# A layer norm turned to nodes on partitions and joined with the table that follows it

## The edit

A tile of 128 nodes is turned by TensorE so that nodes lie on partitions: the two halves of the sums and the 8 denominators. VectorE takes the reciprocal of 8 denominators per node and scales the sums; GpSimd adds `x`, which is loaded as rows again with the bias row added; VectorE takes the moments with its statistics instructions; ScalarE normalizes; TensorE turns the tile back; ScalarE copies it twice (`x1T`, `hT`). The table matmuls and the bias addition of the tile follow at once in the same block, in unrolled stages with leads. The spreading of `dinv` comes after the last tile. The bias that ScalarE added to `hT` in an earlier block is gone. The weights of layers 2 to 5 are loaded after the rows of `x`. All eleven old stage functions of the layer norm block are removed with the block.

```diff
-        with nc.Block() as block:
...
-                pipelined(pe, [(4, denominators), (2, mean), (1, variance)], JT, 2)
...
-                pipelined(pool, [(3, total), (0, normal)], JT, 2)
...
-                pipelined(act, [(2, square), (1, deviation), (0, keep)], JT, 2)
...
-                pipelined(dve, [(5, inverse), (4, part), (2, centre), (0, rooted)], JT, 2)
...
+        def staggered(stages):
+            most = max(lead for lead, _ in stages)
+            for n in range(-most, TT):
+                for lead, stage in stages:
+                    if 0 <= n + lead < TT:
+                        stage(n + lead)
...
 (sync)
+                load_x(sp, 1)
+                sp.dma_start(W_all[:, 0:HALVES, :], W_rows[:, 0:HALVES, :]).then_inc(gw_in, 16)
+                for to, v in ((b_rows, b), (be_rows, be)):
+                    sp.dma_start(to, v.rearrange("(a l) n -> a (l n)", a=1).to_broadcast([P, L * D])).then_inc(gw_in, 16)
+                for g in range(2, XG - 2):
+                    load_x(sp, g)
+                load_x(sp, XG - 1)
+                sp.wait_ge(ln_z, 4)
+                load_x(sp, XG - 2)
...
 (gpsimd)
+                        def biased(t):
+                            if t % 4 == 0:
+                                pool.wait_ge(x_in(t // 4), 16 * KT + (16 if t else 32))
+                            nc.gpsimd.tensor_tensor(x_row(t), x_row(t), rowbias[:, 0, :], ALU.add).then_inc(ln_xb, 1)
+                        def total(t):
+                            z = ring_b[:, t % RING, :]
+                            pool.wait_ge(ln_xb, t + 1)
+                            pool.wait_ge(ln_part, t + 1)
+                            nc.gpsimd.tensor_tensor(z, z, x_row(t), ALU.add).then_inc(ln_z, 1)
+                        nc.gpsimd.memset(x1T[:, :, TT * P:NP], 0.0)
+                        staggered([(2, biased), (0, total)])
+                        pool.wait_ge(ln_T, TT)
                         nc.gpsimd.memset(acc[:], 0.0).then_inc(acc_zero, UG)
...
 (tensor)
+                def turn(t):
+                    if t >= 2:
+                        pe.wait_ge(ln_part, t - 1)
+                    for a in range(HALVES):
+                        nc.tensor.transpose(ps[t % 2][:, a * P:a * P + P], acc[:, a, tcols(t)], ident[:])
+                    nc.tensor.transpose(ps[t % 2][:, D:D + H], den[:, tcols(t)], ident[0:H, 0:H]).then_inc(ln_T, 1)
+                def back(t):
+                    pe.wait_ge(ln_norm, t + 1)
+                    if t >= 2:
+                        pe.wait_ge(ln_out, t - 1)
+                    for a in range(HALVES):
+                        last = nc.tensor.transpose(ps[2 + t % 2][:, a * P:a * P + P], fifths[:, t % RING, a * P:a * P + P],
+                                                   ident[:])
+                    last.then_inc(ln_back, 1)
+                def first_tables(t):
+                    pe.wait_ge(ln_out, t + 1)
+                    if t == 0:
+                        pe.wait_ge(gw_in, 64 + 48)
+                    if t >= RING:
+                        pe.wait_ge(t_row, of(t - RING))
+                    for a in range(HALVES):
+                        last = nc.tensor.matmul(ps[RING + t % RING][:, 0:D], hT[:, a, tcols(t)],
+                                                W_all[:, a, :], start=(a == 0), stop=(a == HALVES - 1))
+                    last.then_inc(t_mm, 1)
+                staggered([(6, turn), (1, back), (0, first_tables)])
+                pe.wait_ge(t_row, of(TT - 1))
 (then the dinv matmuls of L967 to L974, moved here)
...
 (scalar)
+                def deviation(t):
+                    act.wait_ge(ln_var, t + 1)
+                    nc.scalar.activation(ln_sds[:, t:t + 1], ln_mv[:, t, 1:2], ACT.Sqrt, bias=eps[:]).then_inc(ln_sd, 1)
+                def normal(t):
+                    act.wait_ge(ln_rs, t + 1)
+                    if t >= RING:
+                        act.wait_ge(ln_back, t - RING + 1)
+                    nc.scalar.activation(fifths[:, t % RING, :], ring_b[:, t % RING, :], ACT.Identity,
+                                         scale=ln_rss[:, t:t + 1], bias=ln_shift[:, t:t + 1]).then_inc(ln_norm, 1)
+                def features(t):
+                    act.wait_ge(ln_back, t + 1)
+                    got = ps[2 + t % 2][:, 0:D].rearrange("p (a n) -> p a n", a=HALVES)
+                    nc.scalar.copy(x1T[:, :, tcols(t)], got)
+                    nc.scalar.copy(hT[:, :, tcols(t)], got).then_inc(ln_out, 1)
+                staggered([(3, deviation), (1, features), (2, normal)])
...
 (vector)
+                def rows(l, t):
+                    dve.wait_ge(t_mm, of(l * TT + t))
+                    dve.wait_ge(rows_moved[t % SLOTS], slot_stores(l, t % SLOTS) + 16 * (t // SLOTS))
+                    nc.vector.tensor_tensor(t_rows[:, t % SLOTS, :], ps[t % RING if l else RING + t % RING][:, 0:D],
+                                            b_all[:, l, :], ALU.add).then_inc(t_row, 1)
+                def inverse(t):
+                    dve.wait_ge(ln_T, t + 1)
+                    nc.vector.reciprocal(ln_rden[:, t, :], ps[t % 2][:, D:D + H]).then_inc(ln_rd, 1)
+                def part(t):
+                    dve.wait_ge(ln_rd, t + 1)
+                    if t >= RING:
+                        dve.wait_ge(ln_norm, t - RING + 1)
+                    nc.vector.tensor_tensor(ring_b[:, t % RING, :].rearrange("p (h c) -> p h c", h=H),
+                                            ps[t % 2][:, 0:D].rearrange("p (h c) -> p h c", h=H),
+                                            ln_rden[:, t, :].unsqueeze(2).to_broadcast([P, H, C]),
+                                            ALU.mult).then_inc(ln_part, 1)
+                def moments_1(t):
+                    dve.wait_ge(ln_z, t + 1)
+                    nc.vector.bn_stats(ln_stats[:, t % 16, :], ring_b[:, t % RING, :]).then_inc(ln_st, 1)
+                def variance_1(t):
+                    dve.wait_ge(ln_st, t + 1)
+                    nc.vector.bn_aggr(ln_mv[:, t, :], ln_stats[:, t % 16:t % 16 + 1, :]).then_inc(ln_var, 1)
+                def scale_1(t):
+                    dve.wait_ge(ln_sd, t + 1)
+                    link(nc.vector.reciprocal(ln_rss[:, t:t + 1], ln_sds[:, t:t + 1]))
+                    nc.vector.scalar_tensor_tensor(ln_shift[:, t:t + 1], ln_mv[:, t, 0:1], -1.0, ln_rss[:, t:t + 1],
+                                                   ALU.mult, ALU.mult).then_inc(ln_rs, 1)
...
+                staggered([(6, inverse), (5, part), (4, moments_1), (4, variance_1), (3, scale_1), (0, first_rows)])
+                dve.wait_ge(bc_copy, CG)
```

More of the change, by code:

```diff
@@ L52 @@
 UG = -(-N // (4 * P))
+XG = -(-TT // 4)
 S_RING = 8
@@ L240, in program @@
         bc_mm, bc_copy = sem("bc_mm"), sem("bc_copy")
-        ln_rden, ln_den, ln_part, ln_z, ln_mean, ln_d, ln_sq, ln_var, ln_sd, ln_rs, ln_out = [
-            ring_sem(n, 2) for n in ("ln_rden", "ln_den", "ln_part", "ln_z", "ln_mean", "ln_d", "ln_sq", "ln_var",
-                                     "ln_sd", "ln_rs", "ln_out")]
+        ln_T, ln_rd, ln_part, ln_xb, ln_z, ln_st, ln_var, ln_sd, ln_rs, ln_norm, ln_back, ln_out = [
+            sem(n) for n in ("ln_T", "ln_rd", "ln_part", "ln_xb", "ln_z", "ln_st", "ln_var", "ln_sd", "ln_rs",
+                             "ln_norm", "ln_back", "ln_out")]
         lw_in = sem("lw_in")
@@ L696, in _ @@
             def _(act):
-                for a in range(HALVES):
-                    col = PCOL["bias"] + a
-                    nc.scalar.activation(hT[:, a, :], hT[:, a, :], ACT.Identity, bias=prm[:, col:col + 1])
                 act.wait_ge(deg_done, 1)
@@ L710, in _ @@
                 nc.gpsimd.memset(dinv_b[:, 0:NP], 1e-16)
+                nc.gpsimd.memset(tiles[:, 0, :, :], 0.0)
             @block.vector
@@ L780, in program, with x_home, x_in, load_x @@
         iota_ps = ps[6][:, 0:P]
+        def x_home(g):
+            if 0 < g < XG - 2:
+                return xgd[:, 4 * g - 4:4 * g, :]
+            return (ring_a if g != XG - 1 else tiles.rearrange("p i a n -> p i (a n)"))[:]
+        def x_in(g):
+            return bxg_in[g] if g < NG else bat_in[g - NG]
+        def load_x(eng, g):
+            rows = x[g * 4 * P:min(N, (g + 1) * 4 * P), :]
+            if g < XG - 1:
+                eng.dma_start(x_home(g), rows.rearrange("(i p) d -> p i d", p=P)).then_inc(x_in(g), 16)
+            else:
+                eng.dma_start(tiles[0:N - g * 4 * P, 0, :, :].rearrange("p a n -> p (a n)"), rows).then_inc(x_in(g), 16)
+        def x_row(t):
+            return tiles[:, 0, :, :].rearrange("p a n -> p (a n)") if t == TT - 1 else x_home(t // 4)[:, t % 4, :]
         def pairs(k, c):
@@ L823, in _ @@
                 loads(KT - 1, True)
+                sp.wait_ge(b_ready, (KT - 1) * NC + 1)
+                load_x(sp, 0)
+                sp.dma_start(rowbias[:, 0, :], bias.rearrange("(a n) -> a n", a=1).to_broadcast([P, D])).then_inc(x_in(0), 16)
             @block.tensor
```

(67 more changed lines are left out.)

## The program it belongs to

```python
# L0, H = 8 heads of C = 32
denom = segment_sum(ex, dst)
out = segment_sum(x_j * ex / denom[dst], dst) + bias
x = layernorm(x + out, axis=-1)          # over the 256 features of a node
# L1, five layers
h = x
for l in range(5):
    xl = h @ W[l] + b[l]
    ee = edge_attr @ We[l] + be[l]
    msg = norm * relu(xl[row] + ee)
    conv = zeros.at[col].add(msg) + relu(xl + root[l]) / deg
    hbn = batchnorm(conv)                # relu but for the last layer
    h = hbn + h
x = layernorm(x + h, axis=-1)
```

## Baseline

| what | before |
|---|---|
| median of 3 runs | 3971.61 us |
| the profiled execution: time, span | 3968.2 us, 3966.4 us |
| mean granted clock of TensorE | 0.958 |
| PE busy | 3327.2 us (84%) |
| DVE busy | 2938.5 us (74%) |
| ACT busy | 1680.2 us (42%) |
| POOL busy | 2755.0 us (69%) |

### Profiler output for the unedited kernel

One profiled execution on the slowest core, in us unless ns is written; L12 is line 12 of the kernel. 1 busy time (PEld: TensorE's weight loads), 2 busy tenths in 40 slices (PEclk: granted clock), 3 DMA queues, 4 the chain that ended last, 5 costly groups with the idle time before them and its releaser, 6 DMA issues.

```text
span 3966.4 us, 100334 instructions
## 1 busy us (share of the span) xinstructions
PE 3327.2 (84%) x22507; PEld 2773.1 (70%) x22507; DVE 2938.5 (74%) x8829; ACT 1680.2 (42%) x3911; POOL 2755.0 (69%) x3024
## 2 busy tenths in 40 slices
PE   7999995999888888788888788888788887888885
PEld 6999894999666666666666566666566665666663
DVE  4666667888767777677777677777677777787886
ACT  2444443555334444444444344444344444344444
POOL 4777773777467777577777577777577776677774
PEclk9999997999799999899999899999899998999997
DMA  6999993999255555455555355555355554555553
GB/s 216 304 303 305 301 312 124 330 331 329 74 151 155 157 157 157 118 152 158 156 157 157 118 156 158 157 157 156 117 157 156 158 158 123 150 157 157 157 157 94
DMA packets 392777, 718.77 MB, mean 181 GB/s; under 512 B 69150, under 2 KB 205164, under 8 KB 392569
## 3 DMA queue, kind: packets, MB, share of 16 engines
q0 software_dynamic: 120992, 330.73, 29.1%
q1 hardware_dynamic: 240921, 304.58, 24.6%
q10 hardware_dynamic: 30784, 82.59, 5.4%
HBM read 609.56 MB, written 108.07 MB: 181 GB/s over the span
## 4 chain that ended last, share of the span: by engine, by line
DMA 24%; POOL 12%; DVE 11%; issue 11%; PE 8%; DVEq 4%; ACT 2%; ACTq 0%; POOLq 0%
DMA xg<-gcn_table,src_idx 24%; POOL xg L1141 12%; DVE ring_a L1287 5%; PE ps L1176 3%; PE ps L1159 3%; DVE sums_den L1304 2%; DVEq L203 2%; PE ps L1167 2%; DVE S L1278 2%; ACT ring_b L1211 1%; DVE sums_den L1330 1%; PE ps L1185 1%; DVEq L1304 0%; DVEq L1278 0%; ACT xg L1226 0%
## 5 line engine op out<-in xcount | busy, mean ns | idle before, releaser
L1141 POOL DMA_INDIRECT xg<-gcn_table,src_idx x2080 | 1977.3, 951 | 713.2 <-issue 431.1
L1176 PEld LDWEIGHTS ps<-S,ring_b 128*128 128x128 f32 x8320 | 1154.2, 192 | 902.7 <-ACT ring_b L1211 547.7
L1211 ACT ACTIVATE ring_b<-ring_a,dinv_src 128x256 f32<-128x256 f32 x2080 | 1056.3, 508 | 1622.3 <-DVE ring_a L1287 1622.3
L1176 PE MATMUL ps<-S,ring_b 128*128 128x128 f32 x8320 | 1392.1, 291 | 413.9 <-ACT ring_b L1211 321.5
L1167 PE MATMUL ps<-conv,attr_in 128*128 128x256 f32 x4160 | 1253.6, 384 | 2.6 <-DVE bwd_max L1264 2.6
L1287 DVE TENSOR_TENSOR ring_a<-ps,xg 128x256 f32<-128x256 f32 x2080 | 876.5, 421 | 300.7 <-DMA xg<-gcn_table,src_idx 277.0
L1304 DVE TENSOR_TENSOR sums_den<-sums_den,ps 128x256 f32 x2080 | 862.0, 414 | 182.2 <-PE ps L1176 171.5
L1167 PEld LDWEIGHTS ps<-conv,attr_in 128*128 128x128 f32 x4160 | 638.3, 194 | 5.4 <-DVE bwd_max L1264 4.6
L1278 DVE TENSOR_SCALAR S<-iota_f,dst_rel 128x128 f32<-128x128 f32 x2080 | 636.2, 306 | 5.7 <-issue 0.2
L797 POOL TENSOR_TENSOR xg<-xg,ex_rows 128x256 f32<-128x256 f32 x416 | 243.2, 616 | 132.0 <-DMA xg<-x_l_stash 112.6
L565 PE MATMUL ps<-conv,sums_den 128*128 128x128 f32 x1664 | 313.6, 285 | 0.0
(11 more groups left out here) (201 smaller groups left out, 3078.0 us busy)
## 6 DMA issues: line engine op xcount, KB each, us to landing
attr_in<-attr_T SPq DMA_DIRECT2D x520, 256.0 KB
sums_den<-xr_table SPq DMA_DIRECT2D x416, 128.0 KB
xg<-x_l_stash SPq DMA_DIRECT2D x104, 512.0 KB, 5.7
xg<-gcn_table,src_idx POOLq DMA_INDIRECT x2080
x_l_stash<-xg ACTq DMA_DIRECT2D x52, 512.0 KB
x_l_stash<-sums_den ACTq DMA_DIRECT2D x52, 512.0 KB
attr_T<-attr_out ACTq DMA_DIRECT2D x104, 256.0 KB, 5.2
attr_in<-in_edge_attr SPq DMA_DIRECT2D x78, 256.0 KB, 5.9
```

The lines of the kernel that those rows point to most:

```text
L1141: pool.indirect_dma_start(xgd[:, c, :] if l else xg[:, c, :], None, gcn_table if l else gcn0_table, bass.IndirectOffsetOnAxis(ap=src_idx[: ...
L1176: last = nc.tensor.matmul(o[:, a * P:a * P + P], ring_b[:, c % RING, a * P:a * P + P], S[:, c % RING, :], start=True, stop=True)
L1211: nc.scalar.activation(ring_b[:, c % RING, :], ring_a[:, c % RING, :], ACT.Relu, scale=dinv_src[:, ds(k * NC + c, 1)]).then_inc(c_msg, 1)
```

## Expected

The stage between last accumulation and first gather bounds the saving: 65 us for 25 tiles, 8 us filling and 3.5 us tail make 76.5 us instead of 104.7, 28 us less: 3943 us, range 3926 to 3958 us.

## Measured

The kernel now needs 1.1% less time.

The changed kernel takes 3926.22 us (median of 4 runs, 3924.39 to 3932.02) against 3971.72 us (4 runs) before: 45.5 us less, a ratio of 0.9888 with a 95% interval from 0.9871 to 0.9905.

What follows compares the result with a forecast made beforehand.

Steps and rivals of the forecast that it cites:

- all of the stage is on the path: Last accumulation to first gather, 104.7 us before: nothing else can go on, so all saved there comes off the end.
- `dinv` would hide under the first gather: Broadcast of the inverse square roots runs while the first gather lands and should hide there, give or take 2 us.
- 2.6 us per tile: Merged pipeline of layer norm and tables: average time taken per tile, 65 us for 25 tiles.
- 2.3 us for VectorE: VectorE per tile: three passes of 256 elements, 1.28 us, plus four short instructions with waits, estimated at 1.0 us.
- 2.2 us for ScalarE's loop: Per tile: normalize, transpose back, copy twice, normalize the next; some 1.4 us of ScalarE plus PE step and handovers.
- near 3 us for PE at a clock of 0.50: PE's 0.87 us per tile of matmul and five transposes roughly doubles at clock 0.50 and may become the longest.
- filling and tail: Ends of the merged pipeline: 8 us to fill it, 3.5 us from last table row to gather, as before.
- The fear that did not come: Some twelve handovers per tile over four engines don't overlap: 4 us a tile, stage 111 us, kernel about 3978 us.

## Looking back

### Why the prediction was right in direction and too small in size

The forecast was 3943 us, from 3926 to 3958 us, and faster; the kernel took 3926.2 us, 45.5 us less than before instead of 28, at the very edge of the range.

**The main cause of the gain.** Between the last accumulation of the attention layer and the first gather of the message layers nothing else of the kernel can run, and that stage fell from 104.7 to 59.1 us. Three things left its path, by the traces: the table's 22.3 us now run inside the layer norm's pipeline (1.6 us are left behind it); the layer norm itself, which the wide reciprocals of VectorE had paced, takes 52.2 instead of 71.0 us; the 8.0 us in which `dinv` was spread and a barrier passed run beside the first gather. Runs show each. With the tables put back behind the layer norm the kernel took 3950.8 us, 24.6 us more than the changed kernel: the merge is the largest part. With `dinv` spread ahead of them as well it took 3957.8 us, another 7.0 us. What is left then, mainly the layer norm turned to nodes on partitions, is worth 12.9 us by the medians (3957.8 against 3970.7 us for the kernel before, measured beside it) and 16.6 us by the traced stage. With copies in place of the two wide reciprocals, which leaves out both divisions, the kernel before took 3951.4 us, 19.3 us less than it had. Its layer norm then took 50.3 us, and the turned one without the tables 54.9 us; so the slow part of the old layer norm was these reciprocals, and the turned layout gained by making them small, not by being faster otherwise.

**Right: that all of the stage is on the path.** The forecast took every microsecond saved there off the end. The stage lost 45.6 us and the median 45.5 us. So close a match is partly chance: in the variants measured (tables apart, `dinv` ahead, copies, a third copy) the change of the traced stage and that of the median were up to 4 us apart.

**Right: that `dinv` would hide under the first gather.** It ended at 1071.5 us, and the gathered rows came at 1077.2 us.

**Wrong in size: 2.6 us per tile.** The forecast took this as an average, between 2.3 us for VectorE or 2.2 us for ScalarE's loop and near 3 us for PE at a clock of 0.50. This is the step that failed, 65 us for 25 tiles where 41 us were taken: 1.67 us each once the pipeline ran. It had two sources.

- Lengths were added up as if instructions stood in line. The forecast gave VectorE 2.3 us: three passes at 0.425 us and an estimated 1.0 us for four short instructions. The row lengths after do add up to 1.98 us, but the trace has them start one after another in 1.67 us, without idle time: the reciprocal of 0.21 us is followed after 0.12 us. On ScalarE a copy of 0.37 us is followed after 0.27 us, and the normalization of 0.61 us by the next square root after 0.50 us (1038.05 to 1038.55 us). The Trainium skill ("ScalarE: Activation LUTs", What ACT_TABLE_LOAD costs) says that back-to-back ACTIVATEs overlap by about 93 ns; the trace agrees, with 0.11 us there and 0.10 us between the copies. The loop named in the forecast (normalize, transpose back, copy twice) was the right limit, but at 1.67 us, not at 2.2. With one more copy in it a tile took 1.95 us, and PE stood idle for 0.27 us of each. In the last tiles of the changed kernel, where PE has nothing left to turn and waits 0.37 us per tile, a tile took 1.67 us all the same.
- The clock was taken as it was before, part of the time at 0.50, which would make PE the longest. At that clock its price was right: one tile took 2.95 us with PE busy throughout. But the granted clock was 0.50 only while the pipeline filled (1014 to 1024 us), 0.86 on average in the next 10 us, then 1.00. The table matmuls did that: with the tables taken out of the pipeline the clock stayed at 0.50 from 1014 us to the end of the layer norm, and a tile took 1.92 instead of 1.67 us. The Trainium skill ("TensorE: Matmul & The Clock Gate", Part 1) says that "the default state is throttled, and activity releases the throttle"; these two traces agree. A tile with more work for PE took less time.

**Wrong in size, the other way: filling and tail.** Filling the pipeline was given 8 us, without a working, and took 13.1 us up to the first table row (1011.0 to 1024.15 us). In it GpSimd waits 1.46 us for rows of `x`, VectorE spends 1.48 us on adding the two bias rows, and each turn waits for the tile two before it at the clock of 0.50; no run takes these apart. From the last table row to the gather were 5.2 us, not 3.5. Together that cost 6.9 us, which hid part of the error in the tile: 76.5 us foretold, 59.1 us taken. Here the forecast had luck: without these 6.9 us the kernel would have taken about 3919 us (an estimate from these figures), below the range. Why the tail is longer stays open: it was 5.4 us with the tables apart, 3.9 us with `dinv` spread ahead of them, and 4.3 us with the third copy in the merged pipeline.

**The fear that did not come.** The handovers of a tile over four engines did not stretch a tile to 4 us. Stages with leads of one to six tiles covered all but one loop.

### What to carry to other kernels

Where a stage lies alone between two big ones, look for what paces it and for work behind it that depends on one tile only: here a slow instruction on a wide operand (a reciprocal of 256 columns, 1.7 us) and a table that had waited for the last tile. When a pipeline is priced from a trace, take the distance from start to start of neighbouring instructions, not the sum of their lengths, and look for the loop that no lead breaks. Price PE at the clock that the merged stage will have: dense work that moves into a sparse one can make a tile of it faster, here 1.67 us instead of 1.92.

### What the runs showed of the hardware that was not expected

- A denser TensorE shortened its own transposes. Two 128 x 128 transposes took 0.69 us in a layer norm without the table matmuls (clock 0.50 from 1014 us on) and 0.44 us with them (clock 1.00), so merging was worth the table's 21 us and 2.7 us of the layer norm besides.
- The time of VectorE's reciprocal follows the columns and not the partitions: 1.73 us for 128 x 256 and about the same, 1.68 us, for 8 x 256, against 0.28 us for a copy of either. 128 x 8 took 0.21 us and 128 x 1 0.13 us. Denominators of 8 heads laid across 8 partitions cost as much as full tiles; with nodes on partitions they cost next to nothing.
